# Block 1's statistics among block 0's matmuls, v scaled out of PSUM and weighed on VectorE, low parts on GpSimd later

## The chip, the cores and the metric

The kernel runs on one core of one Trainium2 chip. What counts is the device time of one execution in microseconds (us). Before the change the median of three runs is 1982.63 us (1979.99 to 1983.3). One more execution was profiled: it took 1980.73 us, and all figures of the trace come from it.

## The reference

The input x has 4096 tokens of 512 features. Both halves of the layer modulate a layer norm with vectors (shift sa, scale ca, gate ga, and sb, cb, gb) made from one row c.

```python
mod = (silu(c) @ wmod).reshape(6 vectors of 512)       # sa, ca, ga, sb, cb, gb
h = layernorm(x) * (1 + ca) + sa
q, k, v = split(rms(h) @ w_qkv.T)
w = exp(rms(k))
y = sigmoid(rms(q)) * cumsum(w * v) / (cumsum(w) + 1e-6)   # running sums over tokens
u, g = split(y @ w_swiglu.T)                                # 2048 each
x = x + ga * (h + (u * silu(g)) @ w_out.T)
h = layernorm(x) * (1 + cb) + sb
x = x + gb * rms(fp4_mlp(h))                                # weights packed in 4 bits
```

`rms(z)` divides z by the root of its mean square.

## The kernel before, in words

Features lie on the 128 partitions, tokens along the free dimension. The tokens are cut in 8 blocks of 512; a block of 512 features is four tiles (c = 0 to 3) of 128x512. The function `mixer` computes the first half of the layer, `ffn` the second. Each engine has its own instruction stream, written out by hand, and semaphores alone tie the streams together. Nothing is reordered: an instruction that waits holds back all that stands behind it on its engine.

Each fp32 weight matrix and each activation is used as a pair of f16 arrays, a high part (ScalarE's rounded copy) and a low part (the difference), and three matmuls of 128x512 stand for each product. The 1024 KB pieces of the weights are loaded in fp32 and split in the kernel: `split` (L971) makes a high part on ScalarE, `split_low` a low part, on GpSimd (L1141) or on VectorE (L1451). The pieces are PK, PV, PQ (the projections), PU[0..3] and PG[0..3] (both halves of the hidden layer), PO[0..3] (the output matrix). `HIGHS`, `POOL_LOWS` and `DVE_LOWS` (L325) give the order in which the engines count them, so that others can wait for them.

A block goes through these steps. Mean and variance of x over the features: a matmul with a matrix of 1/512 sums over partitions. It is done either tile by tile on TensorE (`reduce_tiles`, four fp32 matmuls) or on one tile that GpSimd has summed before (`reduce`, one fp32 matmul). VAR, HSQ, KSQ and QSQ name the mean squares of centred x, h, k and q. ScalarE squares the tiles, takes the root (`sqrt`), VectorE inverts it (`inverse`) and multiplies. Then come h, its high and low part (H), twelve groups of 12 matmuls (`qkv_group`: four for each of q, k, v), copies out of PSUM by ScalarE (`copy_out`), norms of k and q, exp(k), v times exp(k) ("weighing"), running sums (`scan`, a VectorE instruction), the denominator, its reciprocal, y, and y's parts. Then `swiglu` on TensorE runs 16 steps j of two groups of 12 matmuls (g and u), an output group one step behind; VectorE's `hidden` (L1278), ScalarE's `silu` and `high`, GpSimd's `low` stand between them.

Work is staggered. While `swiglu` runs on block b, the other engines take block b+1 from k and q to y (s2) and block b+2 from x to H (s1). Blocks 0 and 1 are special: nothing runs ahead of them. Their work is written out in the "early" functions: on TensorE at L738, ScalarE at L983 to L1025, GpSimd at L1146 to L1157, VectorE at L1502 to L1534, and then `iteration(0, ...)` on each engine. Block 1's H lies in X, its x in X2. The modulation vectors come from `modulation(part)` on VectorE (L1456): part 0 has eight products (sa and ca), parts 1 to 4 have four each. Their weights wmod lie until then in the low half of pieces PU[2], PG[2], PU[3], PG[3], and the split of such a piece waits for the products of its part. All loads are issued by SyncE in program order.

The banks of the projections of blocks 0 and 1 are four (`QKV_BANK`): group n waits until group n-4 is copied out.

Of the kernel before, what the change touches and what calls it, by code (L numbers as in the profile page):

```python
# [15 lines left out]
ALU = mybir.AluOpType  # L16
# [73 lines left out]
def mixer(nc, v):  # L90
# [16 lines left out]
    with ExitStack() as ctx:  # L107
# [3 lines left out]
        def sem(name):  # L111
# [45 lines left out]
                      (MEAN, 1): O_BANK[1], (VAR, 1): O_BANK[1], (HSQ, 1): O_BANK[1], (KSQ, 0): O_BANK[0]}  # L157
# [6 lines left out]
        RING = [SQ[0][:, 0, :], SQ[0][:, 1, :], SQ2[:, 0, :], SQ2[:, 1, :]]  # L164
        QKV_BANK = [bank[0], bank[1], bank[6], bank[7]]
# [413 lines left out]
        def _(pe):  # L579
# [10 lines left out]
            def bank_read(kind, b):  # L590
# [5 lines left out]
                elif isinstance(b, int) and b == 0 or kind == MEAN and early(b):  # L596
                    pass
                elif kind == KSQ:
# [16 lines left out]
            def reduce_tiles(kind, b):  # L615

                for c in range(DT):
                    if kind == MEAN:
                        tile, sums = X01[b][:, c, :], tile_sum
                        if b == 0:  # L620
                            pe.wait_ge(x0_loaded[c], 16)
                        else:
                            pe.wait_ge(x1_loaded, 16)
# [23 lines left out]
            def early_qkv(b):  # L647

                for n in range(QKV):
# [13 lines left out]
                if b == 1:  # L663
                    reduce(KSQ, 1)
# [34 lines left out]
            def swiglu(b, s2, s1):  # L699
                pe.wait_ge(Y_high, DT * (b + 1))  # L700
                pe.wait_ge(Y_low, DT * (b + 1))
                for j in range(FT):

                    for which, out, done, read in ((1, G_BANK, g_done, g_silu), (0, U_BANK, u_done, ug_ready)):
                        if j % DT == 0 and isinstance(b, int) and b == 0:
                            wait_low(pe, (PU, PG)[which][j // DT])
                        if j == 0:
# [3 lines left out]
                            if which == 0:  # L711
# [8 lines left out]
                        mm.then_inc(done, 1)  # L720
                    if s1 and j in (2, 6, 11):
# [16 lines left out]
            reduce_tiles(MEAN, 0)  # L738
# [10 lines left out]
        def _(act):  # L749
# [12 lines left out]
            def early_square(kind, b, tiles=range(DT)):  # L762
                use = nth_squares(kind, b)
                for c in tiles:
                    act.wait_ge(centred if kind == VAR else h_ready, DT * b + c + 1)
                    if use:
                        act.wait_ge(sq_sum[0], 3 * use)
                        act.wait_ge(reduced[0], {(VAR, 1): 2, (HSQ, 0): 2, (HSQ, 1): 5}[kind, b])
                    nc.scalar.activation(RING[c], X01[b][:, c, :], ACT.Square).then_inc(squared[0], 1)

            def early_modulate(b, c):
                act.wait_ge(scaled, DT * b + c + 1)
                nc.scalar.activation(X01[b][:, c, :], X01[b][:, c, :], ACT.Identity, bias=mod[:, SA][:, c:c + 1],
                                     scale=mod[:, CA][:, c:c + 1]).then_inc(h_ready, 1)

            def early_high(b, c):
                act.wait_ge(h_ready, DT * b + c + 1)
                if c == 0 and b == 1:
                    act.wait_ge(H_low, DT)
                    act.wait_ge(h_stored, 16)  # L780
                nc.scalar.activation(H01[b][:, 0, c, :], X01[b][:, c, :], ACT.Copy).then_inc(H_high, 1)

            def early_square_qk(kind, b, buf, c):
# [3 lines left out]
                if c >= 2:  # L787
# [3 lines left out]
                nc.scalar.activation(SQ[1][:, c % 2, :], buf[:, c, :], ACT.Square).then_inc(squared[1], 1)  # L791
# [133 lines left out]
            def iteration(b, s2, s1):  # L925
                first = isinstance(b, int) and b == 0
                highs = {0: PO[1], 1: PU[2], 4: PG[2], 5: PO[2], 7: PU[3], 8: PG[3], 10: PO[3]} if first else {}
                if s2:
# [5 lines left out]
                    sqrt(KSQ, b + 1)  # L934
                    if not (isinstance(b, int) and b == 0):
                        n_split(b - 1, 0)
                        n_split(b - 1, 1)
                for j in range(FT):
# [26 lines left out]
                    high(b, j)  # L965
                    if j in highs:
# [1171 lines left out]
```

## Time and profile before

| quantity | value |
|---|---|
| median of 3 runs | 1982.63 us |
| profiled execution | 1980.73 us |
| its span | 1978.9 us |
| TensorE matmul busy over the span | 1878.0 us (95%) |
| VectorE busy | 1429.0 us (72%) |
| ScalarE, GpSimd busy | 925.9 us, 932.7 us (47% each) |

```profile
PE   6769999999999999999999999999999999999796
```

The last line is from the page: 40 equal slices of the span, the busy share of TensorE in tenths. Only the first slices, some 150 us, and the end fall below 90%. The profiled execution lies 1.9 us under the median. A timeline row gives the start, the length, the engine and line, the instruction with output and inputs, the count of instructions merged in it, and in brackets the idle time ahead of it and what ended it. GpSimd is POOL, VectorE is DVE, ScalarE is ACT, TensorE is PE, SyncE's queue is SPq.

### The profile page before, as it was taken

Reading aid. Unit: us, or ns where it says so; the run is one execution under the profiler, and the core shown is the slowest. Engines: PE = TensorE matmul, PEld = TensorE weight load, DVE = VectorE, ACT = ScalarE, POOL = GpSimd, SP = SyncE. Lnnn points to the kernel's source line nnn. Section 1 sums busy time; section 2 is a strip of 40 time slices with the busy share of each in tenths; the row PEclk is TensorE's granted clock in tenths of the full one; section 3 lists DMA queues with packets and bytes.
Section 4 is the critical chain, followed back from the end, with each engine's and each line's share of the span. In section 5 each row is a group of like instructions: output and inputs, shape, how many; then the busy total and the mean of one; then the engine's idle time right before and its main releaser. Section 6 shows DMA issues by size and latency. Waiting matters only on the chain. (4 is left out here: it accounts for less than half of the span.)

```text
span 1978.9 us, 25493 instructions
## 1 busy us (share of the span) xinstructions
PE 1878.0 (95%) x8382; PEld 830.0 (42%) x8382; DVE 1429.0 (72%) x1779; ACT 925.9 (47%) x1418; POOL 932.7 (47%) x651
## 2 busy tenths in 40 slices
PE   6769999999999999999999999999999999999796
PEld 2324444444444444444444444444444444444342
DVE  6978866867876877686787686663667766776865
ACT  5545435334334423523533431221676776676573
POOL 2736634314423523432342331221677877878674
PEclk8879999999999999999999999999999999999998
DMA  8310310202112022020111111213301011011011
GB/s 303 119 52 32 112 62 24 81 19 69 50 39 68 19 76 64 18 80 30 57 53 35 48 53 44 86 37 108 141 22 64 1 65 65 12 52 43 0 44 64
DMA packets 71137, 119.38 MB, mean 60 GB/s; under 512 B 5008, under 2 KB 32656, under 8 KB 69648
## 3 DMA queue, kind: packets, MB, share of 16 engines
q1 hardware_dynamic: 71056, 118.40, 18.0%
q8 instruction: 39, 0.64, 0.1%
q14 instruction: 42, 0.34, 0.1%
HBM read 80.11 MB, written 38.27 MB: 60 GB/s over the span
## 5 line engine op out<-in xcount | busy, mean ns | idle before, releaser
L718 PE MATMUL bank<-Y,wsw 128*128 128x512 f16 x3072 | 688.0, 380 | 14.1 <-ACT late L915 10.4
L1109 POOL TENSOR_TENSOR late<-late 128x512 f16<-128x512 f32 x128 | 182.3, 1425 | 621.1 <-ACT late L923 620.4
L718 PEld LDWEIGHTS bank<-Y,wsw 128*128 128x128 f16 x3072 | 299.1, 98 | 386.6 <-ACT late L915 13.3
L2057 DVE SCALAR_TENSOR_TENSOR f_A<-bank,gu_s,f_A 128x512 f32<-128x512 f32 x352 | 260.1, 743 | 170.0 <-ACT f_A L1876 164.5
L695 PE MATMUL bank<-late,wout 128*128 128x512 f16 x1536 | 352.4, 379 | 2.9 <-POOL late L1109 2.9
L1951 POOL TENSOR_TENSOR f_A<-f_A 128x512 f32<-128x512 f32 x176 | 259.7, 1476 | 127.0 <-DVE f_A L2057 127.0
L1876 ACT ACTIVATE f_A<-bank,gu_s 128x512 f32<-128x512 f32 x338 | 231.4, 686 | 158.7 <-PE bank L1808 141.0
L1767 PE MATMUL bank<-f_HH,f_down_hi 128*128 128x512 f16 x704 | 267.5, 381 | 10.0 <-POOL f_HH L1968 9.8
L643 PE MATMUL bank<-H,wqkv 128*128 128x512 f16 x1008 | 225.7, 382 | 7.0 <-DVE H L1195 7.0
L695 PEld LDWEIGHTS bank<-late,wout 128*128 128x128 f16 x1536 | 150.0, 98 | 191.5 <-issue 16.0
L1174 DVE TENSOR_TENSOR late<-late,bank 128x512 f32<-128x512 f32 x128 | 87.4, 683 | 196.8 <-PE bank L718 189.8
L915 ACT ACTIVATE late<-bank 128x512 f32<-128x512 f32 x128 | 76.3, 596 | 314.3 <-PE bank L718 268.0
L923 ACT ACTIVATE late<-late 128x512 f16<-128x512 f32 x128 | 80.4, 628 | 269.0 <-DVE late L1174 269.0
L1808 PE MATMUL bank<-H,wqkv 128*128 128x512 f16 x704 | 184.4, 381 | 12.8 <-DVE f_A L2057 10.8
L1808 PE MATMUL bank<-f_H,wqkv 128*128 128x512 f16 x704 | 182.9, 379 | 1.7 <-DVE f_A L2057 1.6
L643 PEld LDWEIGHTS bank<-H,wqkv 128*128 128x128 f16 x1008 | 99.2, 98 | 136.3 <-issue 24.0
L1767 PE MATMUL bank<-f_HH,f_down_lo 128*128 128x512 f16 x352 | 134.4, 382 | 0.0
L1968 POOL TENSOR_TENSOR f_HH<-f_A,f_HH 128x512 f16<-128x512 f32 x88 | 108.0, 1227 | 15.9 <-ACT f_HH L1882 15.4
L1767 PEld LDWEIGHTS bank<-f_HH,f_down_hi 128*128 128x128 f16 x704 | 69.2, 98 | 104.9 <-issue 25.8
L1808 PEld LDWEIGHTS bank<-H,wqkv 128*128 128x128 bf16 x704 | 66.7, 98 | 105.0 <-DVE f_A L2057 22.5
L1265 DVE RECIPROCAL K<-K 128x512 f32<-128x512 f32 x32 | 107.0, 3344 | 0.0
L1808 PEld LDWEIGHTS bank<-f_H,wqkv 128*128 128x128 bf16 x704 | 67.6, 98 | 89.6 <-DVE f_A L2057 9.0
(198 smaller groups left out, 2202.9 us busy)
## 6 DMA issues: line engine op xcount, KB each, us to landing
X<-xT SPq DMA_DIRECT2D x14, 1024.0 KB, 5.8
room<-packed SPq DMA_DIRECT2D x48, 176.0 KB, 2.5
h_scratch<-X SPq DMA_DIRECT2D x8, 1024.0 KB, 4.4
f_X<-x_scratch SPq DMA_DIRECT2D x8, 1024.0 KB, 5.6
x_scratch<-X SPq DMA_DIRECT2D x28, 256.0 KB, 2.2
h_scratch<-SQ SPq DMA_DIRECT2D x28, 256.0 KB, 2.2
outT<-f_X SPq DMA_DIRECT2D x7, 1024.0 KB, 4.2
room<-wswT SPq DMA_DIRECT2D x4, 1024.0 KB, 5.3
```

Of the source, the lines that this page charges most:

```text
L643: mm = nc.tensor.matmul(out[:], wqkv[:, pw, k, col:col + P], halves[:, px, k, :], start=(k == 0 and pw == 0 and px == 0), stop=(k == DT - ...
L695: mm = nc.tensor.matmul(O_BANK[c][:], wout[:, pw, j, c * P:(c + 1) * P], UG[:, j % 2, px, :], start=(j == 0 and pw == 0 and px == 0), stop ...
L718: mm = nc.tensor.matmul(out[:], wsw[:, pw, k, col:col + P], Y[:, px, k, :], start=(k == 0 and pw == 0 and px == 0), stop=(k == DT - 1 and ...
L1109: nc.gpsimd.tensor_tensor(UG[:, j % 2, 1, :], G, UG[:, j % 2, 0, :], ALU.subtract).then_inc(UG_low, 1)
L1174: nc.vector.tensor_tensor(dst, a, b_, ALU.mult).then_inc(done, 1)
L1265: nc.vector.reciprocal(K[:, c, :], K[:, c, :]).then_inc(inverted, 1)
L1767: mm = nc.tensor.matmul(O[c][:], w[:, col:col + P], HH[:, slot(j), part, :], start=(j == 0 and w is down_hi and part == 0), stop=(j == I_T ...
L1808: mm = nc.tensor.matmul(EV[ev_bank(j, m, steps)][:], values[:, col:col + P], H[s][:, part, g, :], start=part == 0, stop=part == 1)
L1876: nc.scalar.activation(A[:, slot(j), 2 * which + g // 2, :], EV[ev_bank(j, m, steps)][:], ACT.Copy, scale=gu_s[:, t, g:g + 1]).then_inc(by ...
L1951: nc.gpsimd.tensor_tensor(a, a, A[:, slot(j), 2 * which + 1, :], ALU.add).then_inc(halves, 1)
L1968: nc.gpsimd.tensor_tensor(HH[:, slot(j), 1, :], A[:, slot(j), 0, :], HH[:, slot(j), 0, :], ALU.subtract).then_inc(HH_low, 1)
L2057: nc.vector.scalar_tensor_tensor(a, EV[ev_bank(j, m, steps)][:], gu_s[:, which * I_T + j, g:g + 1], a, ALU.mult, ALU.add).then_inc(by_dve, 1)
```

## The change

Only blocks 0 and 1 and the first `iteration` are concerned.

- Block 0's mean is summed by VectorE (`early_add_x`) and then one matmul, instead of four on TensorE.
- VectorE's `early_scale` multiplies by ca as well, so ScalarE makes H's high part from the scaled tile by adding sa (`early_high`), and VectorE's low part adds sa too. The full h is written later (`early_modulate`, after H's low part), for its squares and its store.
- Block 1's variance is summed tile by tile on TensorE after projection group 1 of block 0 (it was on GpSimd, and one matmul after group 0). HSQ of block 0 comes after group 4 (it was 1), KSQ after group 6 (5).
- GpSimd makes PQ's low part (VectorE did). It waits for H's low parts before PV and for both roots of k and q of block 0 before PG[0]. PU[1] and PU[2] move: PU[1] between the sums of q and PG[1], PU[2] ahead of the loop.
- v of block 0 goes from PSUM to SBUF on VectorE, times the inverse root (`early_v_out`); ScalarE copied it and VectorE scaled it. VectorE weighs it (`early_weigh`; GpSimd did).
- `modulation(2)` moves from ahead of the scans into step 5 of the first loop.
- Block 1: squares of q and k get buffers of their own (`QK_RING`); the mean square of k is reduced after step 0 of the first loop, in another bank, its root is taken after `high(0)`, its inverse after `hidden(0)`. The inverse for q moves ahead of the loop. In the loop the splits of PG[2], PO[2], PU[3], PG[3], PO[3] move one step back.

```diff
-        HIGHS = [PK, PV, PQ, PU[0], PG[0], PO[0], PU[1], PG[1], PO[1], PU[2], PG[2], PO[2], PU[3], PG[3], PO[3]]
-        POOL_LOWS = [PK, PV, PU[0], PG[0], PO[0], PU[1], PG[1], PO[1], PU[2], PG[2], PO[2], PU[3], PO[3]]
-        DVE_LOWS = [PQ, PG[3]]
+        HIGHS = [PK, PV, PQ, PU[0], PG[0], PO[0], PU[1], PU[2], PG[1], PO[1], PG[2], PO[2], PU[3], PG[3], PO[3]]
+        POOL_LOWS = [PK, PV, PQ, PU[0], PG[0], PO[0], PU[1], PG[1], PU[2], PO[1], PG[2], PO[2], PU[3], PO[3]]
+        DVE_LOWS = [PG[3]]
```

TensorE:

```diff
-                    if b == 0 and n == 1:
-                        reduce_tiles(HSQ, 0)
-                    if b == 0 and n in (0, 5, 9):
-                        reduce(*{0: (VAR, 1), 5: (KSQ, 0), 9: (HSQ, 1)}[n])
+                    if b == 0 and n in (1, 4):
+                        reduce_tiles({1: VAR, 4: HSQ}[n], n == 1)
+                    if b == 0 and n in (6, 9):
+                        reduce(*{6: (KSQ, 0), 9: (HSQ, 1)}[n])
...
-                if b == 1:
-                    reduce(KSQ, 1)
...
-                            if which == 0:
+                            if which == 0 and not (isinstance(b, int) and b == 0):
                                 pe.wait_ge(root[1], 2 * (b + 2 if s2 else b + 1))
...
+                    if j == 0 and isinstance(b, int) and b == 0:
+                        reduce(KSQ, 1)
...
-            reduce_tiles(MEAN, 0)
+            reduce(MEAN, 0)
```

ScalarE:

```diff
-                nc.scalar.activation(H01[b][:, 0, c, :], X01[b][:, c, :], ACT.Copy).then_inc(H_high, 1)
+                nc.scalar.activation(H01[b][:, 0, c, :], X01[b][:, c, :], ACT.Identity,
+                                     bias=mod[:, SA][:, c:c + 1]).then_inc(H_high, 1)
...
             early_square(VAR, 0)
+            split(PK)
             sqrt(VAR, 0)
-            split(PK)
-            act.wait_ge(mod_step, 6)
+            for c in range(DT):
+                early_high(0, c)
+            split(PV)
+            early_square(VAR, 1)
             for c in range(DT):
                 early_modulate(0, c)
-                early_high(0, c)
-            early_square(VAR, 1)
-            split(PV)
-            early_square(HSQ, 0)
             sqrt(VAR, 1)
             for c in (0, 1):
                 copy_out(0, c)
                 early_square_qk(KSQ, 0, K, c)
+            early_square(HSQ, 0)
             split(PQ)
             for c in range(DT):
-                early_modulate(1, c)
                 early_high(1, c)
...
             sqrt(HSQ, 0)
-            copy_out(0, DT)
+            for c in range(DT):
+                early_modulate(1, c)
             sqrt(KSQ, 0)
...
             s2_exp(0)
+            act.wait_ge(qkv_out, 2 * DT)
...
+            split(PO[0])
             sqrt(HSQ, 1)
-            split(PO[0])
             sqrt(QSQ, 0)
             split(PU[1])
             s2_exp_q(0)
+            split(PU[2])
```

GpSimd:

```diff
             split_low(PK)
-            early_add_squares(VAR, 1)
+            pool.wait_ge(H_low, DT)
             split_low(PV)
+            split_low(PQ)
             early_add_squares(KSQ, 0)
             early_add_squares(HSQ, 1)
             split_low(PU[0])
-            weigh(0)
             early_add_squares(QSQ, 0)
+            pool.wait_ge(root[1], 2)
             split_low(PG[0])
             split_low(PO[0])
-            split_low(PU[1])
             iteration(0, True, True)
...
                     early_add_squares(QSQ, 1)
+                    split_low(PU[1])
                     split_low(PG[1])
                     early_add_squares(KSQ, 1)
+                    split_low(PU[2])
```

VectorE:

```diff
+            def early_v_out(tiles):
+                dve.wait_ge(qkv_out, DT)
+                for c in tiles:
+                    dve.wait_ge(qkv_done, DT + c + 1)
+                    times(V[:, c, :], QKV_BANK[c][:], dev(HSQ, 0), qkv_out)
+            def early_weigh():
+                for c in range(DT):
+                    dve.wait_ge(k_exp, c + 1)
+                    dve.wait_ge(qkv_out, DT + c + 1)
+                    times(V[:, c, :], K[:, c, :], V[:, c, :], wv_ready)
...
+            early_add_x()
             early_centre(0)
             modulation(0)
...
             early_scale(0)
-            early_centre(1)
-            early_low(0)
+            early_low(0, (0, 1))
+            early_centre(1, (0,))
+            early_low(0, (2,))
+            early_centre(1, (1,))
+            early_low(0, (3,))
+            early_centre(1, (2, 3))
             inverse(VAR, 1)
             early_scale(1)
-            split_low(PQ)
+            early_low(1)
             early_eps(0)
-            early_low(1)
             inverse(HSQ, 0)
+            early_v_out((0, 1))
             modulation(1)
             inverse(KSQ, 0)
             s2_norm_k(0)
-            early_v(0)
-            modulation(2)
+            early_v_out((2, 3))
+            early_weigh()
+            scan(0, K, 0, k_exp, k_run, k_carry, CUM_EPS)
             early_eps(1)
-            scan(0, K, 0, k_exp, k_run, k_carry, CUM_EPS)
             scan(0, V, 1, wv_ready, v_run, v_carry)
...
+            inverse(QSQ, 1)
             iteration(0, True, True)
```

## Rows read from the trace of the kernel before

**Rows 1.** Windows before and in block 0's loop: stretch, length, busy by engine, granted clock.

```profile
0.00:142.00 142.00, 96.31 (x333) 39.80 (x334) 114.06 (x117) 75.60 (x109) 68.98 (x38) 0.86 0.47 165
142.00:240.00 98.00, 94.17 (x420) 41.52 (x418) 86.49 (x90) 45.40 (x56) 59.71 (x29) 0.98 0.22 70
```

**Rows 2.** Waits of TensorE from 0 to 260 us: total, times, longest.

```profile
PE bank L588 <- POOL RSqk L1070: 14.9, 2, 10.0
PE bank L643 <- ACT Q L853: 14.0, 1, 14.0
PE bank L643 <- DVE H L1195: 7.0, 1, 7.0
...
PE bank L695 <- POOL late L1109: 2.4, 1, 2.4
```

**Rows 3.** Timeline of all engines from 54 to 142 us.

```profile
54.19 3.35 DVE L1170 RECIPROCAL late<-late 128x512 f32<-128x512 f32 x1 [2.79 <-ACT late L813]
...
61.11 3.34 DVE L1170 RECIPROCAL RD<-RD 128x512 f32<-128x512 f32 x1
...
63.69 4.07 POOL L1144 TENSOR_TENSOR wsw<-Y,wsw 128x2048 f16<-128x2048 f32 x1
64.49 5.62 DVE L1174 TENSOR_TENSOR K<-K,RD 128x512 f32<-128x512 f32 x4
...
74.59 1.75 DVE L1465 SCALAR_TENSOR_TENSOR wsw<-wsw,RS 128x512 f32<-128x512 f32 x1
...
80.83 10.88 DVE L1246 TENSOR_TENSOR_SCAN K<-run,K 128x512 f32<-128x512 bf16 x4
...
91.64 12.18 DVE L1246 TENSOR_TENSOR_SCAN V<-run,V 128x512 f32<-128x512 bf16 x4
95.54 4.97 POOL L1144 TENSOR_TENSOR wsw<-wout,wsw 128x2048 f16<-128x2048 f32 x1
...
107.10 2.50 DVE L1174 TENSOR_TENSOR Q<-Q,HR 128x512 f32<-128x512 f32 x4
...
112.41 3.34 DVE L1265 RECIPROCAL K<-K 128x512 f32<-128x512 f32 x1
...
139.95 2.07 PE L588 MATMUL bank<-RSqk,ones 128*128 128x512 f32 x2 [4.96 <-POOL RSqk L1070]
```

**Rows 4.** Single instructions of lines L1246 and L1174 over the span: min/median/max ns.

```profile
L1246 DVE TENSOR_TENSOR_SCAN V<-run,carry,V x28: 1252/1264/2110, 187.6 to 1172.3; 128x512 f32<-128x512 bf16 x28
L1174 DVE TENSOR_TENSOR late<-late,bank x128: 654/686/690, 149.3 to 1378.2; 128x512 f32<-128x512 f32 x128
```

**Rows 5.** Timeline of all engines from 0 to 45 us.

```profile
3.55 0.43 SPq L440 DMA_DIRECT2D K<-wqkvT  x1
...
18.74 0.68 DVE L1465 SCALAR_TENSOR_TENSOR wsw<-wsw,RS 128x512 f32<-128x512 f32 x1
18.80 1.90 ACT L980 ACTIVATE wqkv<-K 128x2048 f16<-128x2048 f32 x1
...
19.55 3.35 DVE L1170 RECIPROCAL RD<-RD 128x512 f32<-128x512 f32 x1
...
20.79 4.06 POOL L1144 TENSOR_TENSOR wqkv<-K,wqkv 128x2048 f16<-128x2048 f32 x1 [19.81 <-ACT wqkv L980]
...
30.34 4.18 PE L643 MATMUL bank<-H,wqkv 128*128 128x512 f16 x12 [7.01 <-DVE H L1195]
...
39.22 3.35 DVE L1170 RECIPROCAL late<-late 128x512 f32<-128x512 f32 x1 [7.21 <-ACT late L813]
...
41.64 1.88 PE L629 MATMUL bank<-SQx,ones 128*128 128x512 f32 x4
```

**Rows 6.** DMA issues from 0 to 40 us: KB, median us from issue to landing.

```profile
K<-wqkvT SPq DMA_DIRECT2D x1, 1024.0 KB, 13.3
```

**Rows 7.** ScalarE's groups by line, 0 to 400 us: busy us, mean ns of one.

```profile
L769 ACT ACTIVATE SQx<-X 128x512 f32<-128x512 f32 x8 | 4.6, 619 | 1.5 <-issue 1.5
...
L839 ACT ACTIVATE SQ<-X,mod 128x512 f16<-128x512 f32 x4 | 2.7, 712 | 2.7 <-DVE X L1314 2.7
```

More of the change, by code:

```diff
@@ L164, in mixer @@
         RING = [SQ[0][:, 0, :], SQ[0][:, 1, :], SQ2[:, 0, :], SQ2[:, 1, :]]
+        QK_RING = {(KSQ, 0): [SQ[1][:, c % 2, :] for c in range(DT)], (QSQ, 0): [SQ[1][:, c % 2, :] for c in range(DT)],
+                   (QSQ, 1): LATE, (KSQ, 1): [SQ[f][:, i, :] for f in (1, 0) for i in range(2)]}
         QKV_BANK = [bank[0], bank[1], bank[6], bank[7]]
@@ L597, in bank_read @@
                     pass
+                elif kind == KSQ and early(b):
+                    pe.wait_ge(root[1], 3)
                 elif kind == KSQ:
@@ L926, in iteration @@
                 first = isinstance(b, int) and b == 0
-                highs = {0: PO[1], 1: PU[2], 4: PG[2], 5: PO[2], 7: PU[3], 8: PG[3], 10: PO[3]} if first else {}
+                highs = {0: PO[1], 5: PG[2], 6: PO[2], 8: PU[3], 9: PG[3], 11: PO[3]} if first else {}
                 if s2:
@@ L933, in iteration @@
                     sqrt(QSQ, b + 1)
-                    sqrt(KSQ, b + 1)
-                    if not (isinstance(b, int) and b == 0):
+                    if not first:
+                        sqrt(KSQ, b + 1)
                         n_split(b - 1, 0)
@@ L965, in iteration @@
                     high(b, j)
+                    if first and j == 0:
+                        sqrt(KSQ, 1)
                     if j in highs:
@@ L1055, in early_add_squares @@
                 f, use = FAMILY[kind], nth_squares(kind, b)
-                ring = RING if f == 0 else [SQ[1][:, c % 2, :] for c in range(DT)]
+                ring = RING if f == 0 else QK_RING[kind, b]
                 n = reductions(kind, b)
@@ L1101, in weigh @@
                     if early(b):
[L1102 removed]
+                        pool.wait_ge(v_scaled, c + 1)
                     else:
@@ L1179, in s1_centre, with early_add_x, early_centre @@
                     nc.vector.tensor_tensor(X[:, c, :], X[:, c, :], R_BANK[MEAN][:], ALU.subtract).then_inc(centred, 1)
-            def early_centre(b):
+            def early_add_x():
+                for c in range(2):
+                    dve.wait_ge(x0_loaded[c], 16)
+                nc.vector.tensor_tensor(RS[0][:], X[:, 0, :], X[:, 1, :], ALU.add).then_inc(tile_sum, 1)
+                for c in range(2, DT):
+                    dve.wait_ge(x0_loaded[c], 16)
+                    dve.wait_ge(tile_sum, c - 1)
+                    nc.vector.tensor_tensor(RS[0][:], RS[0][:], X[:, c, :], ALU.add).then_inc(tile_sum, 1)
+            def early_centre(b, tiles=range(DT)):
                 dve.wait_ge(reduced[0], reductions(MEAN, b) + 1)
                 x = X01[b]
-                for c in range(DT):
+                for c in tiles:
                     nc.vector.tensor_tensor(x[:, c, :], x[:, c, :], sum_bank(MEAN, b)[:], ALU.subtract).then_inc(centred, 1)
@@ L1189, in early_scale @@
                 for c in range(DT):
-                    times(X01[b][:, c, :], X01[b][:, c, :], dev(VAR, b), scaled)
+                    nc.vector.scalar_tensor_tensor(X01[b][:, c, :], X01[b][:, c, :], mod[:, CA][:, c:c + 1], dev(VAR, b),
+                                                   ALU.mult, ALU.mult).then_inc(scaled, 1)
             def early_low(b, tiles=range(DT)):
@@ L1366, in iteration @@
                     n_scale(b - 1)
-                if s2:
+                if s2 and norm:
                     inverse(KSQ, b + 1)
@@ L1383, in iteration @@
                         n = b + 1
+                        if j == 0 and not norm:
+                            inverse(KSQ, n)
                         if j == 0:
@@ L1388, in iteration @@
                             n_lower(b - 1, 1)
-                        if j == 0 and not norm:
-                            inverse(HSQ, 1)
-                        if j == 1:
+                        if j == 1 and norm:
                             inverse(QSQ, n)
                         if j == 1 and not norm:
-                            early_v(1)
-                        if j in (1, 2):
+                            inverse(HSQ, n)
+                            early_v(n)
+                        if j in (1, 2) and norm:
                             s2_norm_q(n, range(2 * j - 2, 2 * j))
+                        if j == 2 and not norm:
+                            s2_norm_q(n)
                         if j == 3:
@@ L1439, in iteration @@
                         decode_chunk(*chunks[j])
-                    if not norm and j in (6, 7):
+                    if not norm and j in (5, 6, 7):
                         modulation(j - 3)
@@ L1443, in iteration @@
                         gates()
-                    if not norm and j == 9:
+                    if not norm and j == 10:
                         split_low(PG[3])
```

51 lines of the change are left out of this document (27 added, 24 removed).

## The prediction, made before the result was known

> **What bounds the kernel now.** I read the windows first. Up to 142 us TensorE is busy 96.31 us, so 46 us are lost there; in the first loop's 98 us it lacks 3.83 us [rows 1]. Behind the loop TensorE is full (the slices of the page). The change can only move the start of the loop, and what TensorE waits in it.
>
> The waits show on whom TensorE waits up to there: 14.0 us in one piece on a q copy of block 1, 14.9 us on GpSimd's sums for q and k, 7.0 us on the first H [rows 2]. The q copy needs k's place free, hence the denominator, and so VectorE's chain, which the timeline shows: reciprocal for h at 54.19, modulation, k's reciprocal at 61.11, k and v scaled up to 74.59, modulation(2), k scans at 80.83, v scans at 91.64, reciprocal, q scaled at 107.10, denominators, first inversion at 112.41 [rows 3]. VectorE hardly idles in it. The loop starts at 141.0, about half-way through the last sum (139.95, two passes of 2.07) [rows 3].
>
> Much of this chain is not arithmetic. A v scan takes 1.25 us [rows 4], but the four at 91.64 take 12.18, while GpSimd makes low parts: one takes 4.07 alone and 4.97 beside the scans [rows 3]. The k scaling, four products, takes 5.62 beside GpSimd's low part, which starts at 63.69, and q's four take 2.50 with GpSimd quiet [rows 3]. So two engines exclude one another, instruction by instruction, when VectorE reads two tiles from SBUF. Products with one operand in PSUM are free of it: 128 of them lie between 654 and 690 ns [rows 4]. So are reciprocals: 3.34 at 61.11, beside GpSimd's low part for its last 0.8 us, and 3.34 at 112.41 with GpSimd idle [rows 3]. I price a free product at 0.61 (2.50 for four), a scan at 1.18 (1.25 less the overlap of 0.07), a small GpSimd sum between products at 1.06 (from pairs about 1.67 apart, as 1.75 less the overlap at 74.59), between scans 0.96; a low part between scans at 3.76 (4.94 apart less 1.18) [rows 3, 4].
>
> **The start, to 54 us.** Block 0's mean by VectorE: after the last tile one add (0.68) and one sum of up to 2.07 [rows 3] replace a tile's two passes of about the same length, so centring comes 0.8 later, and the variance too. Most of it is hidden: the reciprocal at 19.55 waits for the modulation's last product, which starts at 18.74 [rows 5]. ScalarE now splits PK ahead of the root: PK lands at 3.55 + 13.3 = 16.85 [rows 5, 6], the split ends at 18.8, the root at 19.7, the reciprocal at 23.1 (before 22.9). GpSimd's low part of PK starts at 18.9 instead of 20.79 [rows 5], lets the running product end and finishes at 23.4. Four scalings end at 25.9; ScalarE's high part with the bias (0.71 [rows 7]) at 26.6, and VectorE's first low part beside it. The first projection starts at 26.6, not 30.34 [rows 5]: 3.7 gained.
>
> Then 4.3 us for group 0 (4.18 [rows 5]), 2.6 for group 1 at full clock, 3.5 for the four variance sums of block 1 (eight passes, 1.88 for four [rows 5]), which GpSimd's sums did in the shadow before. Root 0.7: block 1's reciprocal starts at 37.75 against 39.22 [rows 5]; 1.5 is left. It ends at 41.1, its scalings at 43.6. ScalarE after the root: two copies with squares (2.3), four squares (0.57 each by 4.6 for eight [rows 7]), split of PQ (1.9): 44.0. GpSimd holds PQ's low part from 44.05 to 48.1, and block 1's first high part is ready only at 44.7. So VectorE's four low parts, two SBUF operands each, wait until 48.1 and run with two of GpSimd's sums between them to 52.6. Statistic 0.65, root 0.7: reciprocal for h at 53.95 against 54.19. Of the 3.7 there remains 0.2. That is a cost of PQ's move from VectorE (2.3 us there) to GpSimd (4.07).
>
> **The chain from the h reciprocal to the first inversion.** Before: 112.41 - 54.19 = 58.2. After, piece by piece:
>
> - reciprocal 3.35; two v tiles out of PSUM 1.25 (new; free of exclusion [rows 4]).
> - modulation(1) 4.45: four products and two of block 1's h sums between them (before 3.5).
> - k's reciprocal 3.4, k scaled 4.35: GpSimd's low part of PU[0] runs beside the reciprocal and holds the first product for 1.9 (before 3.4 + 5.54).
> - two v tiles 1.25, weighing 2.45 with GpSimd waiting for q's squares (before 4.56 for scaling; the weighing lay on GpSimd). The two v copies also hold projection groups 10 and 11; TensorE idles there, but nothing on VectorE waits for it: q's squares do, within the scans.
> - modulation(2): 5.6 less.
> - k scans 8.5: four of 1.18 and four sums for q (0.96) (before 10.8).
> - statistic 0.7; v scans 8.8: four, and one low part (PG[0]), which is let go by q's root at about 85.5, when the v scans are half through (before 12.1).
> - q's reciprocal 3.35, beside the low part of PO[0]; q scaled 3.1, 0.65 of it waiting for that part; carries and denominators 2.95 (before 2.89).
>
> Sum 47.9, so 10.3 gained; the first inversion at 101.85.
>
> **From there to the loop.** Before 112.41 to 141.0, 28.6 us. After: four reciprocals 13.4, eight products 4.9, one low part (PU[1]) between an inversion and y 4.3, sums and the rest of PG[1] 2.3, ScalarE's two copies at the end 1.6: 26.5, or 2.1 less. The loop no longer waits for k's sum of block 1, but that sum (0.9) now stands behind step 0: net 1.2. GpSimd makes it in time: the last square comes as the loop starts, step 0 takes some 8 us.
>
> **The loop.** TensorE waited 3.83 [rows 1], 2.4 of it for GpSimd's low part of u times silu(g) [rows 2], behind PU[2], which now comes before the loop. Against this: modulation(2) in step 5 (2.5, up to 5.6), for which the split of PG[2] waits on ScalarE, with `silu` of step 6 behind it and TensorE's group behind that; and k's inverse after `hidden(0)`. VectorE is busy 86.49 of 98 us [rows 1], so it has room, though not in each step. I take the balance as nothing; the bounds are -3.8 (all waits gone) and +4 (each of PG[2]'s split and low part a step late by 2).
>
> **Sum.** 0.2 + 10.3 + 1.2 = 11.7. Against the profiled execution 1980.73 - 11.7 = 1969.0; that execution lies 1.9 under the median, so I say 1982.63 - 11.7 = 1971 (1970.9).
>
> **Unknown costs, from both sides.** High part with bias: 0.62 to 0.80 a tile, no gain or loss over 0.5. The clock at the loop's start: TensorE then idled 2.5 us instead of 5; up to 2 us gained, at worst as before. Exclusive pairs: free (as beside reciprocals), or a full low part for each product that meets one, 4.07 in place of what I put: 2.2 more for PU[0], 3.4 for PO[0], 3.5 for PG[1]. I take the middle, since the rows show a request served when the running instruction ends.
>
> **Rivals.** (a) PK's low part comes between modulation products seven and eight: its request falls within 0.1 us of the last product's start (18.8 to 18.74 [rows 5]). Then that product waits 4.07, the reciprocal starts at 23.6, and 3.6 is lost at once, with no slack behind it: 1974.5. For it: the closeness. Against it: the product was there first. The Trainium skill (SBUF — State Buffer, Who interferes with whom) says that issue order, not the shape of the instruction, decides who blocks, and that the pair is held for the whole instruction; the 4.97 beside the scans agrees with the order.
>
> (b) The low parts meet products in the other places as well: 2.2 + 3.4 + 3.5 = 9.1 lost, 1980, no change. Against it: PU[0] and PO[0] are released close to a reciprocal.
>
> (c) Slower: VectorE bounds the loop. In steps 0 to 8 it has k's inverse behind ScalarE's root and a table load, scalings, 8 scans, 3 modulations; and PG[2] and PO[2] are now held on GpSimd beside modulation(3) and (4), whose eight products each can wait for a low part. Each us by which a step's `hidden` is late comes out at the end. It decides from 12 us over those nine steps and makes the kernel slower by over 0.2% from 16; at 18 over, 2 per step, 1989. For it: 11.5 us of slack in 98 [rows 1]. Against it: GpSimd did as much work in those steps before, and lost TensorE 3.83.
>
> (d) Better: waits in the loop gone (3.8) and the clock up at its start (2): 1965.
>
> **How the numbers follow.** Forecast 0.44, (a) 0.20, (b) 0.12, (c) 0.11, (d) 0.13. Within 0.2%, 4 us, a measurement here can't tell a change: (b) is same; faster 0.77, same 0.12, slower 0.11. Range: from 1963.5, under (d), to 1983, over (b); (c) stays out, and the tails of (b) and (d).
>
> **What would show it.** Right: first projection at 26.6 (30.2 under (a)), block 0's h reciprocal at 54, the first inversion at 102, the loop at 129 to 130, TensorE's waits in the loop 2 to 6. Wrong: scans still 11 or more us per four; k scaling near 5; PQ's low part not ahead of block 1's low parts; waits of TensorE on `hidden` over 12 us in the loop.

## The result, and the profile after

The changed kernel takes 1973.54 us (median of 6 runs, 1971.52 to 1974.71); the kernel before, run beside it, 1980.77 (median of 6, 1979.99 to 1983.3). The ratio is 0.9959 [0.9947, 0.997]: 7.2 us faster, where 11.7 were forecast. The profiled execution took 1974.62 us with a span of 1972.8, so it is 6.1 under the profiled one of before; the text below says where the extra microsecond is.

The windows of the changed kernel, one up to the loop and one of 98 us in it (columns: stretch and its length, then busy time and instructions of PE, PEld, DVE, ACT and POOL, granted clock, DMA share, GB/s), answer to [rows 1]:

```profile
0.00:135.00 135.00, 96.58 (x350) 40.52 (x351) 112.19 (x116) 77.36 (x108) 67.22 (x33) 0.91 0.50 173
135.00:233.00 98.00, 91.87 (x407) 40.29 (x406) 85.23 (x98) 44.38 (x55) 55.72 (x30) 0.98 0.22 70
```

By 135 us TensorE has been busy as long as by 142 before (96.58 against 96.31), at a higher granted clock (0.91 against 0.86), and 4 us of the loop are already behind it. The loop's first matmuls of before, from its timeline:

```profile
141.82 12.55 PE L718 MATMUL bank<-Y,wsw 128*128 128x512 f16 x48
```

So the loop started at 141.82 before; the 141.0 of the prediction is the start of its first weight load (140.97), which runs ahead while k's sum is still being made. Now it starts at 130.74 (below): 11.1 us gained up to there. Within the loop TensorE lacks 6.1 us of 98, not 3.8, and the clock is 0.98 as before.

The timeline of the changed kernel, the start (columns: start, length, engine, line, operation, how many, and in brackets the idle time before and what ended it), answers to [rows 5]:

```profile
19.49 4.45 POOL L1157 TENSOR_TENSOR wqkv<-K,wqkv 128x2048 f16<-128x2048 f32 x1 [18.52 <-ACT wqkv L992]
20.06 3.91 DVE L1523 TENSOR_SCALAR mod<-mod 128x4 f32<-128x4 f32 x1
20.84 0.69 ACT L823 ACTIVATE RD<-bank,eps 128x512 f32<-128x512 f32 x1 [1.43 <-PE bank L631]
23.88 3.34 DVE L1184 RECIPROCAL RD<-RD 128x512 f32<-128x512 f32 x1
30.81 6.81 PE L645 MATMUL bank<-H,wqkv 128*128 128x512 f16 x24 [6.57 <-ACT H L785]
41.81 3.35 DVE L1184 RECIPROCAL late<-late 128x512 f32<-128x512 f32 x1 [6.77 <-ACT late L823]
48.03 4.07 POOL L1157 TENSOR_TENSOR wqkv<-Q,wqkv 128x2048 f16<-128x2048 f32 x1 [10.02 <-ACT wqkv L992]
48.60 8.06 DVE L1219 SCALAR_TENSOR_TENSOR X<-X,mod 128x512 f16<-128x512 f32 x4 [0.66 <-ACT X L785]
58.08 3.35 DVE L1184 RECIPROCAL late<-late 128x512 f32<-128x512 f32 x1 [0.81 <-ACT late L823]
```

Block 0's root is done at 21.53, yet the reciprocal starts at 23.88. Ahead of it on VectorE is an addition on four numbers a partition (`add_one`), which takes 3.91 us: it ends when GpSimd's low part of PK, begun 0.57 earlier, ends. The first projection starts at 30.81 (forecast 26.6) and the h reciprocal at 58.08, 3.9 later than before.

The same view from the h reciprocal to the loop, which answers to [rows 3]:

```profile
71.69 2.97 DVE L1188 TENSOR_TENSOR K<-K,RD 128x512 f32<-128x512 f32 x4
78.19 7.65 DVE L1283 TENSOR_TENSOR_SCAN K<-run,K 128x512 f32<-128x512 bf16 x4
86.34 8.81 DVE L1283 TENSOR_TENSOR_SCAN V<-run,V 128x512 f32<-128x512 bf16 x4
89.04 5.03 POOL L1157 TENSOR_TENSOR wsw<-room,wsw 128x2048 f16<-128x2048 f32 x1 [2.15 <-ACT HR L821]
98.43 2.93 DVE L1188 TENSOR_TENSOR Q<-Q,HR 128x512 f32<-128x512 f32 x4
104.18 3.34 DVE L1302 RECIPROCAL K<-K 128x512 f32<-128x512 f32 x1
130.74 5.34 PE L718 MATMUL bank<-Y,wsw 128*128 128x512 f16 x24 [2.26 <-ACT V L863]
```

K's scaling takes 2.97 (5.62 before), its scans 7.65 (10.88), v's 8.81 (12.18). From the h reciprocal to the first inversion there are 46.1 us instead of 58.2, and from there to the loop 26.6 instead of 29.4.

TensorE's waits in the loop, from 135 to 260 us (columns: for which engine, tile and line; us in total, times, longest), which answer to [rows 2]:

```profile
PE bank L718 <- DVE late L1188: 3.6, 3, 2.4
PE bank L718 <- ACT late L925: 1.3, 1, 1.3
PE bank L695 <- POOL late L1120: 1.2, 1, 1.2
```

And the rows of the timeline behind them:

```profile
186.53 1.91 ACT L992 ACTIVATE wsw<-room 128x2048 f16<-128x2048 f32 x1 [5.72 <-DVE wsw L1505]
188.99 5.35 PE L718 MATMUL bank<-Y,wsw 128*128 128x512 f16 x24 [1.32 <-ACT late L925]
192.90 4.36 DVE L1505 SCALAR_TENSOR_TENSOR wsw<-wsw,RS 128x512 f32<-128x512 f32 x1
210.21 4.26 PE L718 MATMUL bank<-Y,wsw 128*128 128x512 f16 x12 [2.43 <-DVE late L1188]
214.26 2.98 PE L695 MATMUL bank<-late,wout 128*128 128x512 f16 x12
```

ScalarE's split of PG[2] stands 5.72 us waiting for modulation(2), `silu` behind it is late, and TensorE waits 1.32 for that. Modulation(3)'s first product then lasts 4.36 instead of 0.68, beside GpSimd's low part of PG[2], and modulation(4)'s first 3.17, beside that of PO[2]. TensorE waits 2.43 for step 8's `hidden`, and the two groups behind that wait take 4.26 and 2.98 instead of 2.75 each: the granted clock is 0.66 there. That fall of the clock comes in some executions of the kernel only. The repeated run below waits as long at the same place and keeps full clock, as its row shows, and of the eight profiles with this wait two have the fall:

```profile
211.64 2.76 PE L718 MATMUL bank<-Y,wsw 128*128 128x512 f16 x12 [2.42 <-DVE late L1188]
```

The first projection behind the loop (2.75 us for 12 matmuls) starts at 264.56, against 272.67 before: 8.1 gained. That stays nearly to the end (8.1 at 1370 us, 7.4 at 1810); then the profiled execution loses 1.2 near 1825 us, where the granted clock fell to 0.66 for 5 us and stayed at 1.00 in the execution of before. The medians differ by 7.2.

### The profile page after: what moved, and what is told of

It is laid out like the page before. It is cut to its first block and busy times, and to the rows that moved or that the text cites. A ratio compares the mean times of both kernels' runs of the same rounds, so it can differ in the third digit from the quotient of the medians.

```text
span 1972.8 us, 25496 instructions
## 1 busy us (share of the span) xinstructions
PE 1876.5 (95%) x8382; PEld 829.6 (42%) x8382; DVE 1421.0 (72%) x1785; ACT 926.9 (47%) x1416; POOL 927.1 (47%) x645
## 5 line engine op out<-in xcount | busy, mean ns | idle before, releaser
L718 PE MATMUL bank<-Y,wsw 128*128 128x512 f16 x3072 | 687.7, 380 | 19.9 <-ACT late L925 11.7
L1998 POOL TENSOR_TENSOR f_A<-f_A 128x512 f32<-128x512 f32 x176 | 260.3, 1479 | 127.9 <-DVE f_A L2104 127.7
L1814 PE MATMUL bank<-f_HH,f_down_hi 128*128 128x512 f16 x704 | 268.1, 382 | 10.4 <-POOL f_HH L2015 9.8
L645 PE MATMUL bank<-H,wqkv 128*128 128x512 f16 x1008 | 227.8, 384 | 10.4 <-ACT H L785 6.6
```

What stands on the lines that cost most here:

```text
L645: mm = nc.tensor.matmul(out[:], wqkv[:, pw, k, col:col + P], halves[:, px, k, :], start=(k == 0 and pw == 0 and px == 0), stop=(k == DT - ...
L718: mm = nc.tensor.matmul(out[:], wsw[:, pw, k, col:col + P], Y[:, px, k, :], start=(k == 0 and pw == 0 and px == 0), stop=(k == DT - 1 and ...
L1814: mm = nc.tensor.matmul(O[c][:], w[:, col:col + P], HH[:, slot(j), part, :], start=(j == 0 and w is down_hi and part == 0), stop=(j == I_T ...
L1998: nc.gpsimd.tensor_tensor(a, a, A[:, slot(j), 2 * which + 1, :], ALU.add).then_inc(halves, 1)
```

## The experiments

Each is the changed kernel with the edits shown or named. The kernel before had medians of 1980.68, 1981.46 and 1980.7 beside the three groups of runs. "Gained" is against the changed kernel's 1973.5; differences under 2 us are not clear of zero.

**The changed kernel once more.**

> The changed kernel itself, beside the three that follow. Every theory expects what was measured before: 0.9959 of the kernel before, about 7 us less (1973.5 against 1980.8).

1973.52 us, ratio 0.9965 [0.9952, 0.9979]. The medians agree, but this profile has block 1's variance reciprocal at 43.23 instead of 41.81, the h reciprocal at 59.50 instead of 58.08, and the loop at 132.17 instead of 130.74. The clock makes this difference: from 34 to 36 us, among the first projections, it was 0.50 here and 1.00 in the first profile. The loop, on the other hand, takes 132.1 us here and 133.8 there (130.74 to 264.56), since step 8 keeps full clock here. So starts of one kernel lie over 1 us apart, and single milestones are read below only for differences well above that.

**PK's low part on GpSimd waits until `add_one` is done.**

```diff
             nc.gpsimd.iota(lane[:], ...).then_inc(lane_ready, 1)
+            pool.wait_ge(mod_step, 6)
             split_low(PK)
```

> The changed kernel, but GpSimd begins PK's low part only when VectorE has added 1 to the scale (mod_step 6). Theory A: that addition, 128x4, took 3.91 us because the low part held it, and the reciprocal behind it started at 23.88 instead of when the root was ready, 21.55. Then the reciprocal starts at 21.6, the first projection at about 28.5 (30.81), the h reciprocal of block 0 at about 55.8 (58.08), and 2.3 us go to the end: 1971.2. Rival B: the start is late for the mean and the clock of its sums alone, and the low part, now later by 0.7 us, only meets the scalings instead: reciprocal at 21.6 but the scalings held until 24.2 or later, gain under 0.5 us at the first projection, 1973.5.

1969.56 us, 0.9944 [0.993, 0.9957]: 4.0 gained. The timeline of this run:

```profile
19.70 0.17 DVE L1524 TENSOR_SCALAR mod<-mod 128x4 f32<-128x4 f32 x1
19.78 3.35 DVE L1185 RECIPROCAL RD<-RD 128x512 f32<-128x512 f32 x1
54.52 3.35 DVE L1185 RECIPROCAL late<-late 128x512 f32<-128x512 f32 x1 [0.81 <-ACT late L823]
```

The same addition takes 0.17 and the reciprocal follows at once. The first projection starts at 27.36 and the h reciprocal 3.6 earlier. The delay at the start comes out at the end in full: there is no slack on this path. The gain is above the 2.3 expected because the root itself moves: it was done at 21.53 in the changed kernel's profile and at 19.59 in this one. In the eight profiles with the addition held, the reciprocal starts between 22.96 and 24.22, while their roots are done anywhere between 19.20 and 21.54; in the five with the addition free it starts between 19.78 and 21.50.

**The same, with block 0's mean back on TensorE.**

```diff
-            reduce(MEAN, 0)
+            reduce_tiles(MEAN, 0)
...
-            early_add_x()
             early_centre(0)
```

> As the run before, and block 0's mean is summed on TensorE again, tile by tile. Theory A: the mean on VectorE put centring off by 1.3 us (11.50 against 10.22) and left TensorE's clock lower during the variance sums (ended 20.8 against 18.2), together 2.0 us at the reciprocal. With both undone the reciprocal starts at about 20.1, 3.8 us before that of the changed kernel, and the end comes 3.8 us earlier: 1969.7. Rival B: the variance sums end at 18.2 but the split of PK, which stands ahead of the root and ended at 19.4, sets the root, so it gains at most 0.3 us over the run before in the reciprocal beyond 20.1; and from the h reciprocal on, PQ's low part, bound to ScalarE's split of PQ, holds what was gained: no more than 1 us over the run before.

1970.45 us, 0.9947 [0.9934, 0.9961]: the same as without this edit, so the theory that VectorE's mean costs 2 us falls. In this profile the variance sums do end early, at 18.81, but the split of PK, which stands ahead of the root and began at 18.33, puts the root's end at 20.81; the reciprocal came at 20.97, behind the modulation. Who makes block 0's mean does not matter in this order of ScalarE's work; no run tried another.

**PQ's low part on GpSimd behind k's sums of squares.**

```diff
             split_low(PV)
-            split_low(PQ)
             early_add_squares(KSQ, 0)
+            split_low(PQ)
```

> The changed kernel, but GpSimd makes PQ's low part after the sums of k's squares instead of before them. Theory A: PQ's low part (48.03 to 52.1) holds the first of block 1's low parts on VectorE, and the k sums behind it alternate with the others; these four took 8.06 us instead of 2.5, and the statistic and the h reciprocal came late by that. Then the four low parts end near 51, the statistic waits for TensorE's sum of h (52.1), the h reciprocal starts at about 53.6 instead of 58.08, PQ's low part runs beside it, and the end comes 4 to 4.5 us earlier: 1969.2. Rival B: ScalarE's third and fourth square of k wait for GpSimd's sums and the root of h stands behind them, so with the sums moved forward the root gains, but projection groups 8 to 11 now wait for PQ's low part (58 or later) and q's sums and the scans with them: 0 to 1.5 us gained, 1972 to 1973.5.

1971.6 us, 0.9953 [0.9939, 0.9966]: 1.9 gained, between the two theories and by itself not quite clear of zero. The timeline of this run, block 1's four low parts and the h reciprocal:

```profile
50.12 2.74 DVE L1219 SCALAR_TENSOR_TENSOR X<-X,mod 128x512 f16<-128x512 f32 x4 [0.64 <-ACT X L785]
55.74 3.35 DVE L1184 RECIPROCAL late<-late 128x512 f32<-128x512 f32 x1 [1.24 <-ACT late L823]
```

The four take 2.74 instead of 8.06. With block 1's reciprocal where the repeated run has it (43.33 and 43.23), the h reciprocal comes 3.8 earlier and the loop 3.0. Where the rest went was not taken apart; TensorE's wait of 5.3 us for v's copies is as long in the repeated run (5.5).

**Both edits of the start.**

> The changed kernel with two edits that were tried alone: GpSimd's low part of PK waits for the addition to the scale (4.0 us alone), and the low part of PQ comes after k's sums (1.9 us alone). Theory A: they lie one behind the other on VectorE's chain to the h reciprocal, so they add: h reciprocal at about 50.5 to 52, 6 us faster than the changed kernel, 1967.6. Rival B: with the h reciprocal earlier, TensorE's projection groups and the sum of h (HSQ after group 4, PQ's low part before group 8) become the bound: 4 us, no more than the better one alone, 1969.5.

1966.11 us, 0.9925 [0.9912, 0.9939]: 7.4 gained. The two gains add, and a little more (4.0 and 1.9 alone): beside the first edit, the second is worth 3.4. The h reciprocal starts at 52.98, the loop at 126.39.

**K's sum of block 1 ahead of the loop again.**

```diff
-                            if which == 0 and not (isinstance(b, int) and b == 0):
+                            if which == 0:
...
-                    if j == 0 and isinstance(b, int) and b == 0:
-                        reduce(KSQ, 1)
```

(with the bank and root of that sum as before)

> The changed kernel with one part undone: block 1's mean square of k is reduced before the loop again, in its old bank, its root taken before the loop, and the loop's first u group waits for it. Theory A: the loop starts behind GpSimd's last sum (132.5) at about 133.5 instead of 130.74, and TensorE, idle for 5 us instead of 2.3, goes through step 0 at the lower clock, 8.2 us instead of 5.2 as before the change; 0.9 us come back, since the sum no longer stands behind step 0: 4.9 us slower than the changed kernel, 1978.4. Rival B: the clock of step 0 has nothing to do with this wait; only the later start counts: 1.9 us slower, 1975.4. Rival C: the loop's later waits (6.1 us) absorb the delay, since VectorE has k's reciprocal earlier: no difference, 1973.5.

1974.81 us, 0.9968 [0.9956, 0.9979]: 1.3 lost, not clear of zero. The theory that the move is worth 4.9 falls. The timeline of this run, and a window behind it (columns as above):

```profile
132.28 1.74 PE L591 MATMUL bank<-RSqk,ones 128*128 128x512 f32 x2 [4.02 <-POOL RSqk L1077]
133.81 11.64 PE L718 MATMUL bank<-Y,wsw 128*128 128x512 f16 x48
```

```profile
133.00:137.00 4.00, 4.00 (x12) 0.62 0.02 5
```

TensorE idles 4.02 us ahead of the sum and the loop's first 4 us have a mean granted clock of 0.62 (1.00 is the upper of TensorE's two levels, 2.4 GHz, and 0.50 the lower, 1.2 GHz). The window of before at the same point, and of the changed kernel:

```profile
141.00:145.00 4.00, 4.00 (x10) 0.50 0.02 4
```

```profile
133.00:137.00 4.00, 4.00 (x19) 1.00 0.04 10
```

So step 0 began at half clock before, where 4.96 us of idle time stood ahead of the sum, and runs at full clock now, behind 2.26. The first 48 matmuls took 12.55 us before and take two times 5.34 now: some 2 us of the gain, and not the 3 that the 8.2 in the expectation would give, which counts from 141.0. With the old order they take 11.64, about 1 more than now, so by this run the order of k's sum accounts for about 1 of the 2; the rest was not taken apart.

**Modulation(1) and (2) each one place earlier, none in step 5.**

```diff
-                    if not norm and j in (5, 6, 7):
+                    if not norm and j in (6, 7):
...
             early_centre(1, (2, 3))
+            modulation(1)
             inverse(VAR, 1)
...
             early_v_out((0, 1))
-            modulation(1)
+            modulation(2)
```

> The changed kernel, but modulation(1) stands where VectorE waits 6.8 us for block 1's variance root, and modulation(2) takes its place before the k reciprocal; step 5 of the loop has none. Theory A: ScalarE's split of PG[2] waited 5.72 us for modulation(2) and TensorE 1.3 us for the silu behind it; both go, VectorE's idle time takes modulation(1) at no cost: 1.3 to 2 us faster than the changed kernel, 1971.5 to 1972.2. Rival B: modulation(1) meets the low part of PV (33.9 to 38.0) and its wmod lands late, so it ends behind the root at 41.8 and pushes the chain by 1 to 2 us, and the loop's gain is lost in the next wait of step 8: 1974 to 1975.

1967.89 us, 0.9933 [0.992, 0.9947]: 5.6 gained, more than either theory had. TensorE's waits up to 260 us, those in the loop, and the loop's first and last rows:

```profile
PE bank L695 <- POOL late L1120: 1.2, 1, 1.2
PE bank L718 <- DVE late L1188: 1.1, 2, 0.8
```

```profile
132.48 5.34 PE L718 MATMUL bank<-Y,wsw 128*128 128x512 f16 x24 [1.53 <-ACT V L863]
260.41 2.75 PE L645 MATMUL bank<-H,wqkv 128*128 128x512 f16 x12
```

The loop takes 127.9 us; the changed kernel's takes 132.1 in the repeated run, and 133.8 in the profile whose clock fell behind step 8's wait. Of the 4.2 between the first two, 3.9 are waits (6.1 to 2.3). The rest of the 5.6 is not accounted for; the fall of the clock, which two profiles show behind a wait that is gone here, may be part of it. Modulation(1) goes into time in which VectorE had waited for block 1's root, so the loop starts no later than in the repeated run. This run shows step 5 of the loop to be the dear place for a modulation.

**The splits and low parts one step earlier besides.**

```diff
-                highs = {0: PO[1], 5: PG[2], 6: PO[2], 8: PU[3], 9: PG[3], 11: PO[3]} if first else {}
+                highs = {0: PO[1], 4: PG[2], 5: PO[2], 7: PU[3], 8: PG[3], 10: PO[3]} if first else {}
```

> As the run before, and the splits and low parts of PG[2], PO[2], PU[3], PG[3], PO[3] go back to the steps in which they stood before the change (one earlier). Theory A: the low parts of PG[2] and PO[2] met modulation(3) and modulation(4), whose first products took 4.36 and 3.17, so the hidden product of step 8 came 2.43 us late and the clock fell behind it, another 1.9; with the steps back, PG[2]'s low part meets only the denominators in step 5 and PO[2]'s meets modulation(3): TensorE's waits in the loop fall to some 2 us, 3 to 4 us faster than the run before: 1968 to 1969. Rival B: each low part meets some product wherever it stands, and the denominators and inversions pay instead: within 1 us of the run before.

1969.25 us, 0.994 [0.9926, 0.9953]: nothing over the run before it. The loop again takes 127.9. One step sooner or later for the splits is free, once the modulation ahead of them is.

**Modulation(2) where it stood before the change, ahead of k's scans.**

```diff
-                    if not norm and j in (5, 6, 7):
+                    if not norm and j in (6, 7):
...
             early_weigh()
+            modulation(2)
             scan(0, K, 0, k_exp, k_run, k_carry, CUM_EPS)
```

> The changed kernel with one part undone: modulation(2) stands ahead of the scans again, step 5 of the loop has none. Theory A: its four products cost VectorE 2.5 us there, since GpSimd has nothing to do at that moment (the 5.6 us of the kernel before came from the weighing on GpSimd beside it), and the loop gets back 4 to 5 us, as the kernel with modulation(1) moved early showed (5.6 us less in all): 2 us faster than the changed kernel, 1971.5; the scans start at about 81. Rival B: it costs 5.6 us on VectorE's chain, as was put in the sum, and the loop gives back 4: 1.6 us slower, 1975. Rival C: what made that kernel faster was modulation(1) ahead of the chain, not the loop: 2.5 us slower, 1976.

1972.1 us, 0.9957 [0.9943, 0.997]: 1.4 gained, not clear of zero. The k scans start at 81.32 with the h reciprocal at 57.69, 3.5 more than in the changed kernel, and the loop takes 127.9 again, 4.2 less than in the repeated run. Up to the first inversion the chain is 3.1 longer (49.2 against 46.1), so by the rows 1.1 us should be gained. Taking modulation(2) out of the chain gained nothing at the end: what the chain won, the loop lost.

**The low parts of PG[0] and PO[0] behind the scans and the denominators.**

```diff
-            pool.wait_ge(root[1], 2)
+            pool.wait_ge(v_run, DT)
             split_low(PG[0])
+            pool.wait_ge(denominator, DT)
             split_low(PO[0])
```

> The changed kernel, but GpSimd's low part of PG[0] waits for the v scans and that of PO[0] for the denominators, so that each begins with a reciprocal of VectorE. Theory A: a low part costs VectorE 3.8 us between v scans and 0.4 before q's products, and nothing beside a reciprocal: the v scans take 5 us instead of 8.81, q scaled 2.5 instead of 2.93, the first inversion comes at about 100 instead of 104.2. The sums for q and the low parts of PU[1] and PG[1] come 4 us later on GpSimd relative to the inversions: they then meet y and its low parts in other places, for 0 to 2 us. 2 to 4 us faster: 1969.5 to 1971.5. Rival B: what is gained in the scans is paid back in whole behind the inversions, as GpSimd has the same work left before the loop, and k's sum comes later too: 1973.5 or above.

1971.34 us, 0.9954 [0.994, 0.9967]: 2.2 gained. Its timeline:

```profile
85.76 4.98 DVE L1284 TENSOR_TENSOR_SCAN V<-run,V 128x512 f32<-128x512 bf16 x4
128.38 7.03 PE L718 MATMUL bank<-Y,wsw 128*128 128x512 f16 x24 [3.78 <-ACT V L863]
```

The v scans take 4.98 instead of 8.81, which is the price of one low part among them, and the chain to the first inversion 42.6 instead of 46.1. Of these 3.5, 1.7 go between the inversion and the loop (28.3 instead of 26.6), and step 0 takes 7.03 instead of 5.34 behind 3.78 us of idle time.

**The start edits and the modulation edit together; then the low parts' edit besides.**

> The changed kernel with the three edits that gained: PK's low part waits for the addition, PQ's low part after k's sums, modulation(1) while VectorE waits for block 1's variance root and modulation(2) in its place. Theory A: start and loop are independent, so the gains add, 7.4 and 5.6 us: 1960.5. Rival B: the start is 4 us earlier now, so wmod of part 1, or the low part of PV beside it, holds modulation(1), it ends behind the variance root, and 2 to 3 us are lost: 1963.

> All four edits: the three of the run e8_start_and_modulation and the low parts that begin with reciprocals. Theory A (gains add): 2 to 4 us under that run, 1956.5 to 1958.5. Rival B: equal to that run or above, 1960.5 to 1962.

1963.11 us, 0.991 [0.9895, 0.9926], and 1963.26, 0.9907 [0.9892, 0.9922]. The first is 10.4 under the changed kernel and 17.6 under the kernel before; the fourth edit adds nothing. Alone, the start edits gained 7.4 and the modulation 5.6; together 10.4. The timeline of the first:

```profile
36.25 0.69 DVE L1506 SCALAR_TENSOR_TENSOR wsw<-wsw,RS 128x512 f32<-128x512 f32 x1 [4.60 <-DMA wsw<-wmodT]
38.71 3.35 DVE L1185 RECIPROCAL late<-late 128x512 f32<-128x512 f32 x1
124.47 5.34 PE L718 MATMUL bank<-Y,wsw 128*128 128x512 f16 x24 [2.08 <-ACT V L863]
```

Block 1's variance reciprocal has no wait in front of it: modulation(1) waits until 36.25 for its weights and ends just then. That costs almost nothing, since the root is done at 38.61. The loop is 4.2 shorter than with the start edits alone (127.9 against 132.1), so 7.4 and 4.2 make 11.6 by the rows, near the 10.4 measured; why the modulation edit alone gave 5.6 is not shown.

## Why the prediction came out as it did

Faster was right, and the largest term was the right one and came near its size. Others missed, and not all in one direction. In the prediction's order:

- **"0.2" at the start: missed by 4.1.** The h reciprocal came at 58.08, not 53.95. The step that failed is the one from the modulation's last product to the reciprocal, forecast to start at 19.75 (23.1, where it was to end, less its 3.35) and measured at 23.88. The text put rival (a), PK's low part meeting that product, at 3.6 us and 0.20, and let only instructions with two SBUF operands be held. What was held is one with a single SBUF operand, right behind the product: 3.91 us beside the low part, 0.17 with the low part moved away. So it was (a)'s place and price with another instruction. The root was late besides, 21.53 for 19.7, since centring came 1.3 later and not 0.8 and the last four passes of the variance sums took 3.12 us instead of 1.88; behind the held addition that did not show. Without the hold 4.0 us were gained at the end. The Trainium skill (SBUF — State Buffer, Who interferes with whom) counts `tensor_scalar`, beside copies and casts, among the operations that can take the pair of ports shared with GpSimd, when their operands meet the conditions of a two-port mode; the two durations agree with that.
- **PQ's low part ahead of block 1's: right.** Forecast 7.9 us for block 1's low parts (44.7 to 52.6), measured 8.06; without the meeting 2.74.
- **"10.3" in the chain: 12.1.** Its terms: k scaled 2.97 (4.35 forecast; PU[0]'s low part cost it almost nothing), k scans 7.65 (8.5), v scans 8.81 (8.8), q scaled 2.93 (3.1), weighing 2.48 (2.45). Against that modulation(1) took 5.64 instead of 4.45: three small sums fell between its products, not two. The term "modulation(2): 5.6 less" is what the rows of before hold, but in the new order its move is worth less: put back ahead of the scans it takes 3.5. The other sizes are read from rows; no run undid v's copies or its weighing on VectorE.
- **"1.2" to the loop.** Forecast 26.5 us from the first inversion, measured 26.6. But before it was 29.4 and not 28.6, since the loop started at 141.82: with the right reading the term would have been 2.0 and the whole sum 12.5. The bound "up to 2 us gained" for the clock at the loop's start was taken at nothing; it gave some 2.
- **The loop, "I take the balance as nothing": missed.** Its waits grew by 2.3 to 6.1, just above the 2 to 6 named, and in the profiled execution 1.7 went in the two groups at a lower clock. The path was the one named (the split of PG[2] behind modulation(2), `silu` behind that, then the later modulations beside the low parts); the size was inside the bound of +4, but not at nothing. Moving that modulation out of the loop made it 4.2 shorter than in the repeated run.
- **The sum.** Up to the loop the changed kernel is 11.1 ahead by the profiles: -3.9 at the start, +12.1 and +2.9. The loop takes 133.8 against 130.85: k's sum adds 0.9, the waits 2.3, the two slow groups 1.7, and step 0 gives back 2. So 8.1 is left behind the loop, and 7.2 at the end. Against the 11.7, the chain gave 1.8 more, the clock of step 0 some 2 and the misread start of the loop 0.8; the start lost 4.1 and the loop's waits and slow groups 4.0. That misses on both sides offset each other in part is luck.

Rivals (b) and (c) did not come: the chain with its other low parts took less than was put, and the loop lost 3.0 in this profile (1.3 in the repeated run) and not 18. Of (d) the clock at the loop's start came, but not the end of the waits.

## What to carry to other kernels

When work is moved to GpSimd, look for every VectorE instruction beside it that touches SBUF twice or is a plain scalar operation, however small: four elements a partition waited 3.9 us here. Work taken out of a chain and put into a loop needs a free place in that loop's order, not only free time on its engine; idle time ahead of the chain, as while waiting for a block's statistics, was the better place. And a shorter wait in front of a TensorE stage can give more than its own length, when the stage then begins at full clock, as step 0 did here (1.00 behind 2.26 us, 0.50 before). Last, a row of one execution need not be the kernel's: the two slow groups in step 8 came in two of eight profiles with the same wait.

## What was not expected of the hardware

- A VectorE addition of 128x4, one operand in SBUF, took 3.91 us beside a GpSimd difference of 128x2048, and 0.17 alone.
- TensorE kept full clock behind idle stretches of 1.53, 2.08 and 2.26 us, and ran the next stage lower behind 3.78 (7.03 us for 24 matmuls instead of 5.34), 4.02 (clock 0.62) and 4.96 (0.50). Behind step 8's wait of 2.42 to 2.43 us both came: 0.66 in the first profile, 1.00 in the repeated one.
- Two profiles of one kernel differ by 1.4 us at block 1's variance reciprocal and keep that to the loop, with the clock at 34 to 36 us 1.00 in one and 0.50 in the other, while the medians of its runs agree to 0.02.
